# Distances with the prototypes stationary in four column groups, row lengths from the variances, and three of four maxima transfers issued by SyncE

## The chip, the cores and the metric

One core of a Trainium2 chip runs the whole program. The metric is device time in microseconds (us) of one launch; lower is better. The engines are TensorE (PE for its matmuls, PEld for its weight loads), VectorE (DVE), ScalarE (ACT), GpSimd (POOL) and SyncE (SP, which here only issues DMAs). Each has its own instruction stream and runs it in order; they wait for each other through semaphores.

## What is computed

The input is x, eight batches of 512 rows of 256 values. Two layers follow. Layer 0 normalises the rows, runs a recurrence over 512 steps with a small state, and multiplies by a gated cell; layer 1 is where the change lies. Cut to layer 1:

```python
xn = layernorm(x)                                   # rows of 256
k, q, v = heads(xn @ W_key.T), heads(xn @ W_query.T), heads(xn @ W_value.T)   # 16 heads of 16
s = project(softmax(causal(q @ k.T)) @ v)           # 512 x 512 scores for each head
# prototypes: 32 of them, each with a map of rank 16
x2 = sum(xn * xn, axis=1);  p2 = sum(prototypes * prototypes, axis=1)
d2 = x2 + p2 - 2 * xn @ prototypes.T                # squared distances, 512 x 32 for each batch
w  = softmax(-sqrt(max(d2, 0)) / t)
topw, topi = top_k(w, 2);  topw = topw / sum(topw)
out = sum over both: topw * (A[topi] @ (B[topi] @ xn) + bias[topi])
x = x + s * silu(out)
```

## The kernel before

**Batches and stages.** The first 370 us or so are layer 0. After that layer 1 runs batch by batch; one batch takes about 79 us. The sixteen heads are worked in four groups of four, one group g for each of the stages 0 to 3 of batch b. A stage has ten steps k. In each, PE makes the tile of turned scores (`turned`, L1181, L1183, then the mask, L1205), ACT takes its exponentials into an arena (L1570), and PE later multiplies these by the values (`values`, L1219, in four column groups of 32). Between the tiles PE already makes the scores of the next group, `scores(b, g, u)` with u from 0 to 10 (L1163, L1165, L1167), in three PSUM banks in rotation, and DVE takes each one's row maxima (`maxima`, L2027). So a score matmul with u over 2 waits for the maxima of u - 2.

**From maxima to the next stage.** The maxima are turned by PE (`maxima_turn`), copied as bfloat16 by ACT (`maxima_high`, L1506, into `nmh`), and their remainder is taken by DVE (`maxima_low`, L2034, into `nml`). Two DMAs of 4 KB then put both into two rows of the queries' tile `Q6`. ACT issues them (`take_maxima`, L1513, two issues one after the other), at step k = 7 of each stage. PE's first turned tile of the next stage (k = 0) waits for both to land. GpSimd has cleared those rows before (`clear_maxima`).

**What else lies in the stages.** Side work is written by hand onto the steps k (u for DVE). For the next batch, stage 1 has the normalisation, its turning (`normal_turn`), four products for queries and keys (`query_key`, L1074, n = 0 to 3, each with ACT's copy to `QF` and `QB` and DVE's remainders, L1939 and `last`, L1943), and at k = 9 the distances to the prototypes (`distance`, L1083). After them come the maxima's turn and two products of values (L1095), and stage 2 begins. Stage 2 has the low-rank experts of batch b (`experts`, L1141), in PSUM banks 6 and 7. Experts 4 waits until DVE has taken the next batch's distances out of bank 6 (`take_distance`, L1957). Later in stage 2 DVE works these on to distances and weights (`distance` at u = 10, `choose`). Stage 3 has `mix` (for batch b + 2) and the low-rank products of batch b + 1 (`low_rank`, L1108, `low_rank_turn`, L1120, `weights_turn`, L1126), with ACT's copies (`take_low_rank`, L1546, and `take_weights`). Stage 0 has the projection of the batch that ends and the values of the next.

**The distances.** For each of four blocks j of 128 rows and both halves k of the 256 values, the turned rows are stationary (128 columns) and the transposed prototypes `w_pt` (32 columns) move: eight matmuls in the program, which the trace shows as sixteen of 32 columns in float32. The result lies in bank 6 with rows on partitions, as DVE needs it.

**The row lengths.** x2 is the sum of squares of a normalised row. ACT takes it with four activations (`square`, L1526, a squaring with a sum) on the normalised rows in `S1`, two each in steps 0 and 1 of stage 2; the squares themselves go to `SG` and are not read. In the part ahead of the first batch these are `early_square`.

**SyncE.** It carries out, in a written order for each stage, the loads and stores: in stage 0 `load_x1`, `load_operands(b, 3)` and `save_x1(b + 1)`; in stage 1 the loads of rows and gates for b + 2 and `save_operands(b + 1, 0)` (issued when its operands are ready); in stage 2 two more saves and two loads; in stage 3 `load_operands(b + 1, 2)` (L349 issues its parts). Each of these can stand behind a wait, and then everything behind it stands too.

## Time and profile before

| | |
|---|---|
| median of three runs | 1049.03 us (1048.84 to 1051.35) |
| profiled execution, its own time | 1050.28 us |
| span of the profiled execution | 1048.5 us |
| mean granted TensorE clock | 0.985 |
| PE busy | 987.3 us (94%), 7322 matmuls |
| PEld busy | 708.4 us (68%) |
| DVE busy | 502.1 us (48%) |
| ACT busy | 508.0 us (48%) |
| POOL busy | 248.5 us (24%) |
| DMA | 93.83 MB, mean 89 GB/s |

PE is busy nearly all the time, but a busy PE is not PE at its peak: a matmul counts as busy while its instruction runs, also where it runs at half the clock. Idle time is given with what ended it, so a row that ends in `[0.40 <-DVE QF L1939]` means 0.40 us idle ahead of it, ended by DVE's instruction on line 1939 that writes `QF`. The order in which PE, DVE and ACT hand work to each other inside one stage decides which of them is waited for, and this is read in the stages themselves, by time.

### The profile page before, as it was taken

How to read it: one execution, taken by the hardware profiler on the slowest of the kernel's cores; microseconds unless marked ns; L12 is line 12 of the kernel's file. 1: busy time of each engine (PE TensorE's matmuls, PEld its weight loads, DVE VectorE, ACT ScalarE, POOL GpSimd, SP SyncE). 2: the span in 40 equal slices, each digit the busy share in tenths (PEclk: the TensorE clock that was granted, in tenths of full speed). 3: DMA queues.
4: the chain of work that ended last, by engine and by line, in shares of the span. 5: the costliest groups of instructions: out<-in, count | busy, mean ns of one | idle time of the engine just before them, and what ended most of it. 6: DMA issues, size and time to landing. Idle time of an engine off the chain costs nothing.

```text
span 1048.5 us, 21916 instructions
## 1 busy us (share of the span) xinstructions
PE 987.3 (94%) x7322; PEld 708.4 (68%) x7322; DVE 502.1 (48%) x1169; ACT 508.0 (48%) x1378; POOL 248.5 (24%) x261
## 2 busy tenths in 40 slices
PE   6999999999999997899999999999999999999885
PEld 3677777777778874675765765765765766766663
DVE  5032113212224465565665665675675666565541
ACT  3344444444444332465465465465465465454433
POOL 5011111200101013324324315315315314301000
PEclk9999999999999998999999999999999999999989
DMA  7412111203100146251461461362362262234110
GB/s 255 152 67 75 51 59 44 67 32 110 60 30 31 52 151 120 91 133 31 125 167 31 110 179 32 96 182 43 91 182 48 80 190 51 71 107 86 32 42 21
DMA packets 68026, 93.83 MB, mean 89 GB/s; under 512 B 11920, under 2 KB 54416, under 8 KB 67984
## 3 DMA queue, kind: packets, MB, share of 16 engines
q1 hardware_dynamic: 61568, 88.44, 30.0%
q10 hardware_dynamic: 6416, 4.85, 1.5%
q8 instruction: 23, 0.38, 0.2%
q14 instruction: 19, 0.16, 0.0%
HBM read 59.41 MB, written 33.59 MB: 89 GB/s over the span
## 4 chain that ended last, share of the span: by engine, by line
PE 81%; DVE 7%; ACT 4%; issue 3%; DMA 2%; ACTq 1%; POOL 0%; DVEq 0%; POOLq 0%
PE PS L930 26%; PE PS L1219 7%; PE PS L1108 6%; PE PS L1141 5%; PE PS L1074 4%; PE PS L917 4%; PE PS L1163 3%; DVE nm L2027 3%; PE PS L1250 3%; PE PS L1095 3%; PE PS L1183 3%; PE PS L1053 2%; PE PS L1181 2%; PE PS L1165 2%; PE PS L1228 1%
## 5 line engine op out<-in xcount | busy, mean ns | idle before, releaser
L930 PE MATMUL PS<-arena 128*128 128x256 f32 x1024 | 314.0, 421 | 0.0
L2027 DVE TENSOR_REDUCE nm<-PS 128x1 f32<-128x512 f32 (+3 forms) x352 | 206.9, 635 | 89.4 <-PE PS L1167 89.2
L1570 ACT ACTIVATE arena<-PS 128x512 f32<-128x512 f32 x256 | 151.9, 600 | 163.7 <-PE PS L1205 162.3
L1416 ACT ACTIVATE arena<-PS 64x8 f32<-64x8 f32 x512 | 88.1, 172 | 193.3 <-PE PS L917 189.9
L917 PEld LDWEIGHTS PS<-arena 128*72 128x72 f32 x1024 | 129.0, 141 | 69.9 <-ACT arena L1416 6.7
L930 PEld LDWEIGHTS PS<-arena 128*128 128x128 f32 x1024 | 155.6, 192 | 0.0
L917 PE MATMUL PS<-arena 128*72 128x8 f32 x1024 | 122.4, 192 | 0.0
L1790 DVE SCALAR_TENSOR_TENSOR arena<-arena 128x512 f32<-128x512 f32 x16 | 11.1, 694 | 228.0 <-ACT arena L1427 228.0
L1181 PE MATMUL PS<-Q,K 128*128 128x128 bf16 x512 | 98.7, 221 | 11.3 <-ACT arena L1570 6.9
L1183 PE MATMUL PS<-Q,K 98*128 98x384 bf16 (+2 forms) x384 | 97.6, 276 | 0.0
L1163 PE MATMUL PS<-K,Q 96*128 96x256 bf16 (+2 forms) x384 | 90.1, 278 | 7.3 <-DMA K<-qk_d 4.5
L1165 PE MATMUL PS<-K,Q 128*128 128x128 bf16 x512 | 85.2, 224 | 0.6 <-DVE nm L2027 0.6
L1219 PE MATMUL PS<-arena 128*32 128x512 f32 (+3 forms) x1024 | 81.0, 459 | 4.0 <-ACT arena L1565 4.0
L792 POOL MEMSET Q<- 2x2048 bf16 x28 | 50.4, 1799 | 107.4 <-PE PS L1205 107.4
L1181 PEld LDWEIGHTS PS<-Q,K 128*128 128x128 bf16 x512 | 49.9, 100 | 35.6 <-issue 15.5
L1141 PE MATMUL PS<-w_a,arena 128*128 128x256 f32 x256 | 69.3, 394 | 0.0
L1167 PE MATMUL PS<-negmask,identb 128*128 128x38 bf16 (+2 forms) x352 | 67.0, 190 | 0.0
L1108 PE MATMUL PS<-w_b,XT 128*128 128x512 f32 x128 | 64.7, 629 | 2.2 <-DVE arena L2012 0.8
L1219 PEld LDWEIGHTS PS<-arena 128*32 128x32 f32 x1024 | 31.0, 114 | 48.4 <-issue 36.0
L1205 PE MATMUL PS<-negmask_t,identb 128*128 128x76 bf16 (+1 forms) x320 | 61.2, 191 | 0.0
L1427 ACT ACTIVATE arena<-PS,arena 128x256 f32<-128x256 f32 x128 | 59.6, 466 | 0.2
L1183 PEld LDWEIGHTS PS<-Q,K 98*128 98x128 bf16 x384 | 37.6, 98 | 28.4 <-issue 15.6
(245 smaller groups left out, 1519.7 us busy)
## 6 DMA issues: line engine op xcount, KB each, us to landing
qk_d<-QB SPq DMA_DIRECT2D x21, 512.0 KB, 3.2
Q<-qk_d SPq DMA_DIRECT2D x32, 192.0 KB, 3.8
K<-qk_d SPq DMA_DIRECT2D x31, 192.0 KB, 4.2
gt_d<-arena SPq DMA_DIRECT2D x16, 256.0 KB, 2.5
wx_d<-arena SPq DMA_DIRECT2D x16, 256.0 KB, 2.5
XT<-xt_d SPq DMA_DIRECT2D x8, 512.0 KB, 4.6
GT<-gt_d SPq DMA_DIRECT2D x8, 512.0 KB, 6.0
WX<-wx_d SPq DMA_DIRECT2D x8, 512.0 KB, 6.9
```

The costliest lines, as they stand in the source:

```text
L917: pe.matmul(PS[0:WIDE, 7, 0:B], w_ab, HB[:, step], start=True, stop=True).then_inc(c_mm.sem, 1)
L930: mm = pe.matmul(o, lhs, rhs, start=first, stop=last, skip_group_check=True)
L1108: mm = pe.matmul(PS[:, 6, :], XT1[:, k, j * P:(j + 1) * P], w_b[:, k], start=(k == 0), stop=(k == KT - 1))
L1141: pe.matmul(o, HMT[:, r, j * P:(j + 1) * P], w_a[:, r], start=(r == 0), stop=False)
L1163: pe.matmul(PS[:, bank, at:at + w], Q6[0:KS, hd, w:w + P], K6[0:KS, hd, 0:w], start=(e == 0), stop=False)
L1165: pe.matmul(PS[:, bank, at + w:at + w + P], Q6[:, hd, w:w + P], K6[:, hd, w:w + P], start=(i == e == 0), stop=False)
L1181: pe.matmul(PS[:, bank, at:at + P], K6[:, h, k:q], Q6[:, h, k:q], start=first, stop=False)
L1183: pe.matmul(PS[:, bank, at + P:at + P + w], K6[0:KM, h, k:q], Q6[0:KM, h, q:T], start=False, stop=False)
L1219: mm = pe.matmul(PS[32 * j:32 * j + 32, 5, kt * P:T], VA[:, kt, GH * g + j], PR[:, g % 2, j, at:at + w], start=(kt == 0), stop=(kt == NT - 1))
L1416: s_.activation(HB[0:ST, nxt], PS[0:ST, 7, 0:B], ACT.Tanh).then_inc(c_h.sem, 1)
L1570: s_.activation(PR[:, g % 2, j, at:at + T], PS[:, bank, :], ACT.Exp).then_inc(t_e.sem, 1)
L2027: v_.tensor_reduce(nm[:, g, h:h + n, i], PS[:, u % 3, 0:n * (i + 1) * P].rearrange("p (n w) -> p n w", n=n), AX.X, ALU.max, negate=True).t ...
```

## The change

Three parts, told here in the order of the diff's functions.

*Distances.* The prototypes `w_pt` become stationary (32 columns), and the turned rows move, 128 columns for each block j. The four blocks use four column groups of the array and write to four groups of 32 partitions of one 128 x 128 tile of bank 6; the loop over the halves k is now outside. That tile has prototypes on partitions. DVE copies it to SBUF (`keep_distance`, ahead of `last` at the end of stage 1), PE turns it (`distance_turn`, a transpose of 128 x 128 into the next columns of bank 6, at k = 1 of stage 2, ahead of the first expert), and `take_distance` takes the turned tile; it moves from the end of stage 1 to u = 4 of stage 2. The part ahead of the first batch has the same steps.

*Row lengths.* For a row normalised with variance v and factor r = (v + eps)^-0.5, the sum of its squares is D v r r, with D = 256. GpSimd makes v r r by two products of 128 x 4 at the end of `deviations`, and DVE's `distance` brings in the factor -D. ACT's `square` and `early_square` go.

*Transfers.* The two issues for the maxima of groups 1 (in stage 0), 2 (in stage 1) and 0 of the next batch (in stage 3) go from ACT to SP, in a new function `send_maxima` with the same two waits. Those of group 3 (stage 2) and the very first of group 0 stay on ACT.

The diff, without the lines that only declare semaphores and tiles:

```diff
@@ -310,6 +312,8 @@
         v_e = count("v_e", 2)
         d_mm = count("d_mm", 1)
+        d_c = count("d_c", 1)
+        d_t = count("d_t", 1)
         d_v = count("d_v", 14)
         d_p = count("d_p", 1)
@@ -541,10 +545,21 @@
                                  ).then_inc(q_st.sem if late else f_st, 16)
 
+            def send_maxima(b, g):
+                heads = slice(g * GH, (g + 1) * GH)
+                sp.wait_ge(m_a.sem, m_a.at(b, g + 1))
+                hold()
+                sp.wait_ge(m_h.sem, m_h.at(b, g + 1))
+                hold()
+                for row, part_of in ((KS, nmh), (KS + 1, nml)):
+                    sp.dma_start(Q6[row:row + 1, heads, :].rearrange("o h (i q) -> o (h i) q", q=P), part_of[:, g]
+                                 ).then_inc(m_ld[g].sem, 16)
+
             def stage0(b, more, first=False):
                 if not first:
                     load_x1(b - 1, more)
                     load_operands(b, 3, True)
+                send_maxima(b, 1)
                 if more:
                     save_x1(b + 1)
@@ -552,6 +567,7 @@
                     load_rows(b + 2)
                     load_gates(b + 2)
+                send_maxima(b, 2)
                 if more:
                     save_operands(b + 1, 0)
@@ -565,6 +581,7 @@
                 if more:
                     load_operands(b + 1, 2, True)
+                    send_maxima(b + 1, 0)
 
             sp.wait_ge(c_gs.sem, c_gs.at(B // 2 + 1, 0))
...
@@ -776,6 +793,11 @@
                 pool.wait_ge(n_rs.sem, n_rs.at(b, 2))
                 g_.tensor_tensor(mrs[:, of], mrs[:, of], rst[:, of], ALU.mult).then_inc(n_mr.sem, 1)
+                if not start:
+                    pool.wait_ge(d_v.sem, d_v.at(b - 1, 2))
+                g_.tensor_tensor(x2[:, :], mv[:, :, 1], rst[:, :], ALU.mult).then_inc(n_sq.sem, 1)
+                pool.wait_ge(n_sq.sem, n_sq.at(b, 1))
+                g_.tensor_tensor(x2[:, :], x2[:, :], rst[:, :], ALU.mult).then_inc(n_x2.sem, 1)
 
             def roots(b):
@@ -795,7 +817,7 @@
             def stage1(b, more, more2):
                 if more:
-                    clear_maxima(b, 0, (n_mr.sem, n_mr.at(b + 1, 2)))
+                    clear_maxima(b, 0, (n_x2.sem, n_x2.at(b + 1, 1)))
                 if more2:
                     add_final(b + 2)
...
@@ -1078,11 +1100,16 @@
 
                 pe.wait_ge(q_r.sem, q_r.at(b, 3))
-                for j in range(NT):
-                    for k in range(KT):
-                        mm = pe.matmul(PS[:, 6, j * NP:(j + 1) * NP], XT1[:, k, j * P:(j + 1) * P],
-                                       w_pt[:, k], start=(k == 0), stop=(k == KT - 1))
+                for k in range(KT):
+                    for j in range(NT):
+                        mm = pe.matmul(PS[j * NP:(j + 1) * NP, 6, 0:P], w_pt[:, k],
+                                       XT1[:, k, j * P:(j + 1) * P], start=(k == 0), stop=(k == KT - 1))
                 mm.then_inc(d_mm.sem, 1)
+
+            def distance_turn(b):
+
+                pe.wait_ge(d_c.sem, d_c.at(b, 1))
+                pe.transpose(PS[:, 6, P:2 * P], dst_t[:, :], ident[:, :]).then_inc(d_t.sem, 1)
 
             def value(b, p, first):
@@ -1299,6 +1326,8 @@
             def stage2(b, more):
                 side = {0: [lambda: values(b, 1)], 2: [lambda: values_turn(b, 1)]}
+                if more:
+                    side[1] = [lambda: distance_turn(b + 1)]
                 for n in range(8):
                     side.setdefault(1 + n, []).append(lambda n=n: experts(b, n, more))
@@ -1338,6 +1367,7 @@
             distance(0)
             fill(FILL[2])
+            distance_turn(0)
             pe.wait_ge(q_r.sem, q_r.at(0, 4))
             pe.wait_ge(d_v.sem, d_v.at(0, 1))
...
@@ -1475,7 +1505,6 @@
                     act.wait_ge(g_t.sem, g_t.at(b, 1))
                     act.wait_ge(s_p.sem, s_p.at(b, 0))
-                    act.wait_ge(n_x2.sem, n_x2.at(b, 0))
                     s_.activation(SG[:, :, :], WX[:, :, :], ACT.Tanh, scale=0.5).then_inc(g_t.sem, 1)
                 else:
@@ -1518,13 +1547,6 @@
                     act.wait_ge(n_tr.sem, n_tr.at(b, k + 1))
                     s_.copy(XT1[:, k], PS[:, 6 + k, :]).then_inc(n_xt.sem, 1)
-
-            def square(b, half):
-
-                act.wait_ge(n_xn.sem, n_xn.at(b, NT))
-                for j in (2 * half, 2 * half + 1):
-                    s_.activation(SG[:, j], S1[:, j], ACT.Square, accum_out=x2[:, j:j + 1]
-                                  ).then_inc(n_x2.sem, 1)
 
             def take_query_key(b, n):
@@ -1596,7 +1618,7 @@
 
             def stage0(b, more, first=False):
-                side = {6: [lambda: maxima_high(b, 1)], 7: [lambda: take_maxima(b, 1)]}
+                side = {6: [lambda: maxima_high(b, 1)]}
                 if first:
                     side[0] = [lambda: take_low_rank(b, 1)]
@@ -1608,7 +1630,7 @@
 
             def stage1(b, more, first=False):
-                side = {1: [lambda: take_values(b, 0)], 6: [lambda: maxima_high(b, 2)], 7: [lambda: take_maxima(b, 2)]}
+                side = {1: [lambda: take_values(b, 0)], 6: [lambda: maxima_high(b, 2)], 7: []}
                 if more:
                     side[0] = [lambda: normalise(b + 1, NT)]
@@ -1626,8 +1648,6 @@
                         9: [lambda: expert_gate(b, 1)]}
                 if more:
-                    side[0] = [lambda: square(b + 1, 0)]
-                    side[1].append(lambda: square(b + 1, 1))
                     side[8].append(lambda: second_odds(b + 1))
                 if more2:
@@ -1643,7 +1663,6 @@
                 if more:
                     side[6] = [lambda: maxima_high(b + 1, 0)]
-                    side[7] = [lambda: take_maxima(b + 1, 0)]
                     for j in range(NT):
                         side.setdefault(4 + j, []).append(lambda j=j: take_low_rank(b + 1, j))
@@ -1651,14 +1670,6 @@
             act.wait_ge(init, 10)
 
-            def early_square(n):
-                act.wait_ge(n_xn.sem, n_xn.at(0, 2 * (n + 1)))
-                act.wait_ge(s_p.sem, s_p.at(0, n + 1))
-                for j in (2 * n, 2 * n + 1):
-                    s_.activation(SG[:, j], S1[:, j], ACT.Square, accum_out=x2[:, j:j + 1]
-                                  ).then_inc(n_x2.sem, 1)
-
-            early_square(0)
             act.wait_ge(p_hq.sem, p_hq.at(0, 1))
             s_.activation(WX[:, HT:], WX[:, HT:], ACT.Tanh).then_inc(g_t.sem, 1)
@@ -1677,7 +1688,6 @@
                 s_.copy(QB[:, 1, c * KT:(c + 1) * KT, HALF:], QF[:, c * KT:(c + 1) * KT, HALF:]
                         ).then_inc(q_1.sem, 1)
-            early_square(1)
             open_gate(1)
             for half in range(2):
...
@@ -1951,20 +1961,24 @@
                                  ).then_inc(v_e.sem, 1)
 
+            def keep_distance(b):
+                dve.wait_ge(d_mm.sem, d_mm.at(b, 1))
+                v_.tensor_copy(dst_t[:, :], PS[:, 6, 0:P]).then_inc(d_c.sem, 1)
+
             def take_distance(b):
 
-                dve.wait_ge(d_mm.sem, d_mm.at(b, 1))
+                dve.wait_ge(d_t.sem, d_t.at(b, 1))
                 v_.scalar_tensor_tensor(out=dst[:, :, :],
-                                        in0=PS[:, 6, 0:NT * NP].rearrange("p (j n) -> p j n", n=NP),
+                                        in0=PS[:, 6, P:P + NT * NP].rearrange("p (j n) -> p j n", n=NP),
                                         scalar=2.0, in1=p2[:, :].unsqueeze(1).to_broadcast([P, NT, NP]),
                                         op0=ALU.mult, op1=ALU.subtract).then_inc(d_v.sem, 1)
...
             def distance(b):
                 dve.wait_ge(d_v.sem, d_v.at(b, 1))
-                dve.wait_ge(n_x2.sem, n_x2.at(b, NT))
-                v_.tensor_tensor(dst[:, :, :], dst[:, :, :],
-                                 x2[:, :].unsqueeze(2).to_broadcast([P, NT, NP]), ALU.subtract
-                                 ).then_inc(d_v.sem, 1)
+                dve.wait_ge(n_x2.sem, n_x2.at(b, 1))
+                v_.scalar_tensor_tensor(out=dst[:, :, :], in0=x2[:, :].unsqueeze(2).to_broadcast([P, NT, NP]),
+                                        scalar=-float(D), in1=dst[:, :, :], op0=ALU.mult, op1=ALU.add
+                                        ).then_inc(d_v.sem, 1)
                 dve.wait_ge(d_v.sem, d_v.at(b, 2))
                 v_.tensor_scalar(dst[:, :, :], dst[:, :, :], 0.0, None, ALU.min).then_inc(d_v.sem, 1)
@@ -2101,13 +2115,14 @@
                     remainder(b + 1, 2)
                     remainder(b + 1, 3)
+                    keep_distance(b + 1)
                     last(b + 1, 0)
                     last(b + 1, 1)
-                    take_distance(b + 1)
 
             def stage2(b, more):
                 side = {6: [lambda: divide(b, 1)]}
                 if more:
+                    side[4] = [lambda: take_distance(b + 1)]
                     side[10] = [lambda: distance(b + 1)]
                 stage(side, (b, 3))
@@ -2155,6 +2170,7 @@
                 v_.tensor_tensor(QB[:, 2, of, HALF:], QF[:, of, HALF:], QB[:, 1, of, HALF:], ALU.subtract
                                  ).then_inc(q_2.sem, 1)
+            keep_distance(0)
             take_distance(0)
             distance(0)
```

## Rows read from the trace of the kernel before

**Rows 1.** The page's fourth part: shares of the chain of waits by engine

```profile
PE 81%; DVE 7%; ACT 4%; issue 3%; DMA 2%; ACTq 1%; POOL 0%; DVEq 0%; POOLq 0%
```

**Rows 2.** Stretches: us, busy (x instructions) PE, PEld, DVE, ACT, POOL; clock, DMA share, GB/s

```profile
442.86:459.31 16.45, 16.00 (x123) 9.30 (x123) 9.12 (x15) 9.50 (x20) 4.15 (x2) 0.97 0.41 142
...
602.15:619.58 17.43, 17.01 (x123) 9.47 (x123) 10.35 (x18) 9.57 (x20) 4.14 (x2) 0.90 0.53 188
682.36:698.37 16.01, 15.56 (x122) 9.14 (x123) 10.01 (x17) 9.78 (x21) 4.15 (x2) 1.00 0.51 182
761.42:777.44 16.02, 15.57 (x123) 9.14 (x123) 10.01 (x17) 9.76 (x21) 4.15 (x2) 1.00 0.49 176
840.77:858.20 17.43, 17.03 (x123) 9.41 (x123) 10.35 (x18) 9.56 (x20) 4.15 (x2) 0.90 0.53 182
920.97:937.22 16.25, 15.45 (x122) 9.16 (x123) 10.04 (x17) 9.48 (x20) 1.80 (x1) 1.00 0.32 111
```

**Rows 3.** Chain in order of time: start, us, engine and line; passage 682 to 698

```profile
691.97 1.04 ACT QB L1537
...
694.13 1.25 DVE QB L1943 x2
...
696.76 1.21 DVE nm L2027 x2
...
698.01 0.28 PE PS L1163
```

**Rows 4.** Timeline: start, us, line, tiles, count [idle, ended by]; PE

```profile
692.11 1.97 PE L1083 MATMUL PS<-w_pt,XT 128*128 128x32 f32 x16 [0.40 <-DVE QF L1939]
```

**Rows 5.** Stretch of L1219 alone: length, busy (x instructions) PE, PEld; clock, DMA

```profile
736.50:736.84 0.34, 0.34 (x12) 0.13 (x4) 1.00 0.00 0
```

**Rows 6.** Groups by form: line, engine, tiles, count | busy us, mean ns | idle, by whom

```profile
L1219 PEld LDWEIGHTS PS<-arena 128*32 128x32 f32 x1024 | 31.0, 114 | 48.4 <-issue 36.0 <-ACT arena L1565 5.4
...
L1957 DVE SCALAR_TENSOR_TENSOR dst<-PS,p 128x128 f32<-128x128 f32 x8 | 2.3, 284 | 0.0
...
L773 POOL TENSOR_TENSOR mrs<-mv,minus 128x4 f32<-128x4 f32 x7 | 1.4, 202 | 0.0
```

**Rows 7.** Stretch, columns as in group 2: inside a passage of clock 0.90

```profile
614.00:618.00 4.00, 4.00 (x31) 1.51 (x33) 4.00 (x7) 2.33 (x6) 0.00 (x0) 0.57 0.85 296
```

**Rows 8.** Timeline of PE: the end of stage 3, the start of stage 0

```profile
730.89 0.66 PE L1120 MATMUL PS<-ident,QF 128*128 128x128 f32 x4 [0.43 <-ACT arena L1546]
...
731.64 0.30 PE L1126 MATMUL PS<-ident,wm 128*128 128x128 f32 x1
731.78 0.22 PE L1181 MATMUL PS<-Q,K 128*128 128x128 bf16 x1
...
732.96 0.23 PE L1181 MATMUL PS<-Q,K 128*128 128x128 bf16 x1 [0.74 <-ACT arena L1570]
...
734.54 2.36 PE L1219 MATMUL PS<-arena 128*32 128x512 f32 x32 [0.44 <-ACT arena L1565]
```

**Rows 9.** Timeline of ACT: the start of stage 2

```profile
697.75 0.60 ACT L1570 ACTIVATE arena<-PS 128x512 f32<-128x512 f32 x1 [1.16 <-PE PS L1205]
```

**Rows 10.** Timeline of ACT and its queue of issues (ACTq): end of stage 3

```profile
731.09 0.61 ACTq L1513 DMA_DIRECT2D Q<-nml  x1
731.81 0.58 ACT L1546 COPY arena<-PS 128x512 f32<-128x512 f32 x1 [0.48 <-PE PS L1120]
```

**Rows 11.** Timeline of weight loads: the last batch, start of stage 2

```profile
1002.54 0.10 PEld L1181 LDWEIGHTS PS<-Q,K 128*128 128x128 bf16 x1 [2.04 <-DMA Q<-nml]
```

**Rows 12.** DMA issues by tile: count, KB each, median us to landing

```profile
Q<-qk_d SPq DMA_DIRECT2D x32, 128.0 KB, 4.1
...
Q<-nml ACTq DMA_DIRECT2D x32, 4.0 KB, 1.8
```

**Rows 13.** Timeline of DVE: the maxima's remainder in stage 3

```profile
728.72 0.28 DVE L2034 TENSOR_TENSOR nml<-PS,nmh 16x128 bf16<-16x128 f32 x1 [0.98 <-ACT nmh L1506]
```

**Rows 14.** Timeline of SP: its last issue ahead of stage 3's end

```profile
714.72 0.42 SPq L349 DMA_DIRECT2D K<-qk_d  x1
```

## What the change is expected to do to the time

> **What bounds the kernel now.** I read the page's chain first: TensorE (PE) holds 81% of the span [rows 1]. Such a chain says where time lies, not what a shorter PE would give, so I went on to the seven passages from stage 1 into stage 2, where the new distances sit. Each is cut from the start of the first query-key matmul (L1074) to the start of the first expert matmul (L1141), with the busy times and the granted clock of each; six of the seven stand in [rows 2]. The reader is to see three kinds: three passages at full clock take 16.01 to 16.02 us (the one not shown is the third, 16.02 us at 1.00), two at a granted clock of 0.90 take 17.43 us, and the first and last of the seven take 16.45 and 16.25 us. Then I read the chain inside one full-clock passage [rows 3]. Its last part isn't PE: ScalarE's cast L1537, VectorE's two subtractions L1943, its first two maxima of the next stage (L2027), and only then the score matmul at 698.01 that waits for those maxima. So at full clock VectorE ends this passage. Last come the steps whose transfers move: the end of stage 3, and the last batch's stage 1.
>
> **The distances.** Before, sixteen matmuls of 32 columns take 1.97 us on PE, after 0.40 us of waiting for VectorE's remainder [rows 4]. After, they are sixteen of 128 columns in four column groups. The nearest row is L1219 of this kernel, which runs in four groups too: its last eight (four groups, two passes, 128 columns) stand in a stretch of 0.34 us [rows 5] (its count of twelve takes in four earlier ones that end there). Two such stretches are 0.68 us at most, 0.45 us if a pass of four takes a third of it. I take 0.6 us, so PE is done 1.3 us sooner. It also starts up to 0.4 us sooner, because ScalarE no longer stands in two transfer issues ahead of the cast on which that remainder waits. That puts at most 1.7 us in PE's hand.
>
> None of it reaches the end of a full-clock passage. VectorE's part of the chain is the same length as before: the copy of the distances (`keep_distance`) goes in front of `last`, and `take_distance` (284 ns each, L1957 [rows 6]), which stood behind it, goes to stage 2. 0.28 us leaves and 0.28 us comes; I count 0, with bounds of -0.1 and +0.1 us. The first maxima still end at about 698, and PE waits for them. The two issues that leave ScalarE shorten nothing there either, as its next steps on that chain wait for PE's eighth tile.
>
> The two slow passages are another matter. From 614 to 618 us the granted clock is 0.57, a mix of the levels 2.4 and 1.2 GHz [rows 7]; ahead of the fall PE had done what it does in every passage, a wait and the sixteen narrow matmuls. There PE ends the passage, and it costs 17.43 - 16.02 = 1.41 us each time [rows 2]. In place of that stretch comes 0.6 us of wide matmuls and then scores and values. I expect those two falls to go: **-2.8 us**. If they stay, PE's 1.7 us in hand still covers most of the 1.41 us. The passage of 16.25 us loses its 0.2 us, which came from one long issue on ScalarE: **-0.2 us**. The one of 16.45 us starts with the clock already low and keeps its time.
>
> **The turn.** `distance_turn` adds one 128x128 transpose to PE in stage 2, right behind the score matmul of 698.01. The nearest is L1126: it begins at 731.64, and the next matmul at 731.78, so PE is held 0.14 us [rows 8]. The copy that it waits for follows the remainder that ends as L1943 begins, at 694.13, over 3 us earlier [rows 3], so the wait costs nothing; were it late, all of the experts and scores would queue behind it. From here on PE sets stage 2, so this is paid: 7 x 0.14 = **+1.0 us** (0.1 to 0.3 us each). `take_distance` then sits between two maxima of VectorE: 0.28 us, hidden while VectorE runs ahead of the scores, 0.2 us if not.
>
> **The lengths.** Four squares leave ScalarE at the start of stage 2. After the first two ScalarE is idle 1.16 us until PE's tile [rows 9], so their going gives 0; for the second two the bound is 0 to 0.05 us, seven times. In their place POOL gets two products of 128x4; its like, L773, takes 202 ns [rows 6]. They come behind the step that the normalisation waits for. Behind them stand only the clearing of the maxima rows and the next additions, which are read a stage or more later: 0, or 0.5 us later for nobody.
>
> **The transfers.** In stages 0, 1 and 3 two issues go from ScalarE to SyncE (SP). In stage 3 they run until 731.09 + 0.61 = 731.70, and the copy L1546 behind them starts at 731.81 [rows 10]. The transposes that it needs end at 730.89 + 0.66 = 731.55 [rows 8], so it can start 0.21 us sooner with the same 0.05 us of handing over. Behind it follow exponentials and weight copies, all on ScalarE, up to the one that L1219 waits for at 734.54 [rows 8]: 0.21 us x 6 = **-1.3 us**; next late is PE's own turn. In the last of the seven the tail is shorter, and I count nothing (bound -0.2 us). In stage 0 ScalarE is not in the chain: 0. In the last batch's stage 1 PE waits 2.04 us for the transfer [rows 11]. ScalarE began it behind an exponential, about 0.4 us after VectorE's part was there: **-0.4 us** (0 to -0.8).
>
> On SP the two new waits and issues (about 0.6 us each, as L1513 [rows 10]) hold up what stands behind them. In stage 0 that is `save_x1`, about 1 us later; its reader, `load_rows`, also waits for the next stage's normalisation, so nothing moves. In stage 1 it is `save_operands(b + 1, 0)`, which waits for a later cast anyway; in stage 3 only the next stage's loads. The transfers now share SP's queue: 1.8 us to landing on ScalarE's, 4.1 us for SP's operand loads [rows 12]. 2.3 us more would be covered in stages 0 and 1: a batch takes 761.42 - 682.36 = 79 us for forty steps, 2 us a step [rows 2], and two steps lie between the issue and PE's need.
>
> **The sum.** -2.8 - 0.2 + 1.0 - 1.3 - 0.4 = -3.7 us against the profiled execution's own 1050.28 us: 1046.6 us. That execution lies 1.25 us above the median of the three runs and 1.07 us below the highest, about one slow passage either way. If the median run has one slow passage less, 1049.03 - 2.3 = 1046.7 us, the same.
>
> **Rivals.** (1) The clock falls as often as before, elsewhere or in PE's new wait for VectorE: the 2.8 us stay, 1049.4 us. For it: PE is idle for up to 1.7 us more in each passage; against: the work around that wait is dense. (2) VectorE's chain isn't what ends the passage, and PE's gain comes through. If about 1 us of the 1.7 arrives in the five passages that are not slow, 1046.6 - 5 = 1041.6 us. For it: PE's own work in a full-clock passage, 15.56 of 16.01 us, leaves little idle time [rows 2], so VectorE's chain can be ahead only by a little; against [rows 3]. (3) The column groups don't overlap. Then the distances take PE as long as now, the slow passages stay, and 1049.4 us comes out. The Trainium skill has a rule that leads here ("TensorE: Matmul & The Clock Gate", Part 3): weight loads overlap running matmuls only where the row group differs, and these groups share all rows. By that rule sixteen loads would each stand in the way, and the time would be that of this rival. The trace speaks against it: L1219's 1024 loads of 114 ns [rows 6] would be 32 x 0.114 = 3.6 us for a set of 32, and the set takes 2.36 us [rows 8]. (4) Slower: in stage 3 the transfer lands late because it is on SP's queue. VectorE's part is ready at 728.72 + 0.28 = 729.0 [rows 13]; two issues of 0.6 us and 4.1 us put the landing at 734.3, where PE now starts its first tile at 732.96 [rows 8]. With 1.1 us of tile and scores behind it, L1219 would start at 735.4, not 734.3: 7 x 1.1 = 7.7 us, 1054.3 us. It decides once the landing takes over some 3 us. The skill's page "DMA: Bandwidth & Descriptors" (section on queues, rings and completion order) has the rule for it: SP and ScalarE own one row of rings each, and a ring is worked off in order. Against it: SP's last issue ahead of it is at 714.72 [rows 14], with 4.1 us to landing, so ten microseconds before the maxima the queue is empty.
>
> **Chances.** Forecast 0.60, with a spread of about 1.5 us; (1) 0.15; (2) 0.12; (3) 0.05; (4) 0.08. The range leaves out (2) and (4): 1044.4 to 1049.6 us. About 0.3%, 3.1 us, is what a measurement of this kernel can tell from no change: faster means under 1045.9 us. (2) and a third of the forecast lie there: 0.33. (4) is slower: 0.08. The same: 0.59.
>
> **What would show it.** Right: passages all near 16.0 us and at clock 1.00; PE idle ahead of the fourth or fifth score of stage 2, with VectorE's maxima as releaser; the sixteen matmuls in about 0.6 us; stage 2 longer by 0.14 us; the copy L1546 without the wait behind issues. Wrong: passages well under 16 us (2), a clock under 1.00 in them (1), sixteen matmuls over 1.5 us (3), or PE waiting for the maxima's transfers at the start of stage 0 (4). The forecast fails most easily at the two slow passages, as they are most of the sum.

## The result, and the profile after

| | before | after |
|---|---|---|
| median | 1049.03 us (7 runs) | 1044.64 us (7 runs, 1042.14 to 1048.22) |
| ratio of the runs | | 0.9952 (95%: 0.9933 to 0.9971), 5.0 us faster (3.0 to 7.0) |
| profiled execution, its own time and span | 1050.28, 1048.5 us | 1044.50, 1042.5 us |
| mean granted clock of that execution | 0.985 | 0.988 |
| PE, ACT, DVE, POOL busy | 987.3, 508.0, 502.1, 248.5 us | 976.7, 495.5, 503.3, 251.7 us |

The forecast was 1046.6 us, most likely "the same". The time lies just inside the lower end of the range, but below the 1045.9 us from which the prediction counts a kernel as faster: 0.48% (0.29 to 0.67).

First the passages from stage 1 into stage 2 of the changed kernel, by stretch, with the columns of [rows 2] (length, busy times, clock, DMA share, GB/s). L1096 is what L1074 was, L1168 what L1141 was; the edges lie 0.1 to 0.2 us earlier than in [rows 2] at both ends, so lengths compare to 0.02 us. Batches 1, 3, 4 and 6 are shown; the other three have the same length.

```profile
441.71:457.78 16.07, 14.63 (x122) 7.86 (x123) 9.18 (x15) 9.44 (x17) 4.15 (x2) 1.00 0.48 167
...
600.49:616.55 16.06, 14.63 (x125) 7.86 (x123) 10.06 (x18) 9.47 (x17) 4.16 (x2) 1.00 0.51 178
679.24:695.31 16.07, 14.63 (x126) 7.86 (x123) 10.07 (x18) 9.47 (x17) 4.15 (x2) 1.00 0.52 179
...
837.05:853.12 16.07, 14.64 (x125) 7.86 (x123) 10.07 (x18) 9.47 (x17) 4.16 (x2) 1.00 0.52 177
```

All seven are alike and at full clock: PE is busy 0.9 us less than in the full-clock passage of [rows 2] (14.63 for 15.56), and none of it arrives at the end, 16.07 for 16.01. The chain in order of time, as [rows 3], and then PE's timeline, in that same passage:

```profile
690.55 0.05 DVE QF L1949
...
691.16 0.28 DVE dst_t L1966
691.44 0.97 DVE QB L1953
...
693.62 1.29 DVE nm L2041 x2
...
694.96 0.28 PE PS L1190
```

```profile
688.66 0.65 PE L1105 MATMUL PS<-XT,w_pt 128*32 128x128 f32 x16
...
691.07 2.36 PE L1246 MATMUL PS<-arena 128*32 128x512 f32 x32 [0.68 <-ACT arena L1587]
...
694.36 0.34 PE L1190 MATMUL PS<-K,Q 96*128 96x384 bf16 x1 [0.57 <-DVE nm L2041]
...
694.96 0.28 PE L1190 MATMUL PS<-K,Q 96*128 96x256 bf16 x1 [0.19 <-DVE nm L2041]
...
695.17 0.31 PE L1112 MATMUL PS<-ident,dst_t 128*128 128x128 f32 x1
695.31 1.07 PE L1168 MATMUL PS<-w_a,arena 128*128 128x256 f32 x4
```

The sixteen matmuls take 0.65 us for 1.97 [rows 4], and nothing stands ahead of them any more. What PE gained it now waits: 0.68 us for ScalarE's exponential, 0.57 + 0.19 us for VectorE's maxima. The copy (0.28 us) is in VectorE's chain where `take_distance` was. The turn holds PE for 0.14 us (695.17 to 695.31).

At the end of stage 3 (as [rows 8] and [rows 10]; ScalarE's copy, then PE), the copy's wait is 0.25 us for 0.48, and PE's wait ahead of stage 0 is 0.51 us for 0.74:

```profile
728.63 0.59 ACT L1568 COPY arena<-PS 128x512 f32<-128x512 f32 x1 [0.25 <-PE PS L1147]
```

```profile
727.94 0.66 PE L1147 MATMUL PS<-ident,QF 128*128 128x128 f32 x4 [0.43 <-ACT arena L1568]
729.77 0.23 PE L1208 MATMUL PS<-Q,K 128*128 128x128 bf16 x1 [0.51 <-ACT arena L1592]
731.37 2.36 PE L1246 MATMUL PS<-arena 128*32 128x512 f32 x32 [0.44 <-ACT arena L1587]
```

The transfers of the maxima land as fast from SyncE's queue as they did from ScalarE's (1.8 us, [rows 12]). DMA issues by tile, count, KB, median us to landing:

```profile
Q<-nml SPq DMA_DIRECT2D x23, 4.0 KB, 1.8
...
Q<-nml ACTq DMA_DIRECT2D x9, 4.0 KB, 2.1
```

Laid out by stages (each from its first turned matmul, summed over the batches), the two executions differ so:

| where | before, us | after, us | difference |
|---|---|---|---|
| batch 0, stage 1 up to the first query-key matmul | 10.77 | 9.58 | -1.19 |
| the seven passages | 115.44 | 112.47 | -2.97 |
| stage 2 behind them, seven times | 95.22 | 94.42 | -0.80 |
| stage 3, seven times | 147.52 | 146.07 | -1.45 |
| last batch, stages 1 and 2 | 33.27 | 33.13 | -0.14 |
| all the rest of layer 1 | | | +0.1 |

These add up to 6.4 us. Ahead of layer 1's first stage and behind the last stage's start the changed kernel is 0.4 us longer, so the spans differ by 6.0 us.

Between 410 and 990 us the granted clock of before is at 0.50 in three stretches of 3.4 us: 440.3 to 443.7, 614.4 to 617.8 and 853.3 to 856.7. After, there is none.

### The profile page after: what moved, and what is told of

The parts are those of the page before. It is cut to its first block, busy times and chain, and to the rows that moved or that the text cites. A ratio compares the mean times of both kernels' runs of the same rounds, so it can differ in the third digit from the quotient of the medians.

```text
span 1042.5 us, 21936 instructions
## 1 busy us (share of the span) xinstructions
PE 976.7 (94%) x7330; PEld 695.7 (67%) x7330; DVE 503.3 (48%) x1177; ACT 495.5 (48%) x1314; POOL 251.7 (24%) x277
## 4 chain that ended last, share of the span: by engine, by line
PE 80%; DVE 8%; ACT 4%; issue 3%; DMA 2%; ACTq 0%; POOL 0%; DVEq 0%; SPq 0%; POOLq 0%
PE PS L952 26%; PE PS L1135 6%; PE PS L1246 6%; PE PS L1168 5%; PE PS L1096 5%; DVE nm L2041 4%; PE PS L939 4%; PE PS L1190 3%; PE PS L1277 3%; PE PS L1122 3%; PE PS L1210 3%; PE PS L1075 2%; PE PS L1208 2%; PE PS L1192 2%; PE PS L1255 1%
## 5 line engine op out<-in xcount | busy, mean ns | idle before, releaser
L1246 PE MATMUL PS<-arena 128*32 128x512 f32 (+3 forms) x1024 | 78.4, 448 | 8.9 <-ACT arena L1587 8.9
L1168 PE MATMUL PS<-w_a,arena 128*128 128x256 f32 x256 | 69.0, 392 | 0.0
```

Source lines behind the costliest of these rows:

```text
L1168: pe.matmul(o, HMT[:, r, j * P:(j + 1) * P], w_a[:, r], start=(r == 0), stop=False)
L1246: mm = pe.matmul(PS[32 * j:32 * j + 32, 5, kt * P:T], VA[:, kt, GH * g + j], PR[:, g % 2, j, at:at + w], start=(kt == 0), stop=(kt == NT - 1))
```

## The experiments

Each was run five rounds beside the kernel before, in four sets with runs of before of their own (60 in all, medians of 1049.11 to 1050.74 us). So kernels of different sets are compared by their ratios; a difference of two medians holds to 1 or 2 us. First the results together. The clock is the mean over the runs of one kernel; for before it was 0.9854 to 0.9870 by set. The diffs below are cut to the lines that make the edit.

| kernel | median, us | ratio to before (95%) | clock, runs |
|---|---|---|---|
| changed kernel | 1044.64 | 0.9952 (0.9933 to 0.9971) | 0.9884, 7 |
| distances alone | 1047.73 | 0.9976 (0.9965 to 0.9988) | 0.9893, 11 |
| transfers alone | 1044.80 | 0.9958 (0.9943 to 0.9974) | 0.9900, 6 |
| row lengths alone | 1049.03 | 0.9989 (0.9979 to 0.9999) | 0.9872, 11 |
| transfers of stage 1 alone | 1047.03 | 0.9972 (0.9959 to 0.9986) | 0.9888, 12 |
| lengths and transfers | 1044.91 | 0.9952 (0.9933 to 0.9971) | 0.9898, 8 |
| changed, narrow ones put back as well | 1042.55 | 0.9920 (0.9901 to 0.9940) | 0.9897, 6 |
| changed, chain shorter | 1064.32 | 1.0152 (1.0130 to 1.0174) | 0.9778, 5 |
| changed, SyncE's order | 1039.98 | 0.9922 (0.9905 to 0.9939) | 0.9895, 6 |
| both | 1033.30 | 0.9842 (0.9821 to 0.9863) | 0.9892, 5 |
| both, distances narrow | 1035.66 | 0.9870 (0.9855 to 0.9884) | 0.9893, 4 |
| both, casts later | 1028.92 | 0.9810 (0.9795 to 0.9826) | 0.9888, 5 |
| both, casts later, distances narrow | 1035.62 | 0.9859 (0.9836 to 0.9883) | 0.9905, 4 |

### The three parts, each alone

**Distances alone**: the kernel before with these lines of the change.

```diff
+mm = pe.matmul(PS[j * NP:(j + 1) * NP, 6, 0:P], w_pt[:, k],
+               XT1[:, k, j * P:(j + 1) * P], start=(k == 0), stop=(k == KT - 1))
+side[1] = [lambda: distance_turn(b + 1)]
+keep_distance(b + 1)
 last(b + 1, 0)
 last(b + 1, 1)
-take_distance(b + 1)
+side[4] = [lambda: take_distance(b + 1)]
```

> Only the distances part of the change on the kernel before (prototypes stationary, the copy, the turn, the later take of the distances); squares and transfers stay with ScalarE. Theory 'clock': the narrow matmuls ahead of the falls of the granted clock are what brings these about, so no passage from stage 1 into stage 2 has a clock under 0.99, the mean clock rises by 0.003 to 0.005, and the time falls by two or three falls of 1.3 us less 0.07 us for each of seven passages: 2 to 3.5 us faster than before. Rival 'chance': falls come and go from run to run with either form, the mean clock is as before, and the time is within 0.7 us of before. Rival 'TensorE sets the passage': 5 us faster or more, passages under 15.5 us.

2.5 us faster (1.3 to 3.7). Its third passage by stretch, and PE's timeline of the fourth:

```profile
601.01:617.08 16.07, 14.70 (x126) 7.87 (x123) 10.06 (x18) 10.78 (x24) 4.15 (x2) 1.00 0.50 177
```

```profile
689.97 0.65 PE L1086 MATMUL PS<-XT,w_pt 128*32 128x128 f32 x16 [0.40 <-DVE QF L1950]
```

Six passages of 16.06 to 16.07 us and a last one of 16.23, all at clock 1.00, though the 0.40 us of waiting ahead of the matmuls is still there. "TensorE sets the passage" falls; "clock" holds in its number (whether narrowness alone is the cause comes below).

**Transfers alone**: `send_maxima` on SyncE in stages 0, 1 and 3, `take_maxima` gone from ScalarE there.

```diff
+send_maxima(b, 1)
+send_maxima(b, 2)
+send_maxima(b + 1, 0)
-side = {6: [lambda: maxima_high(b, 1)], 7: [lambda: take_maxima(b, 1)]}
+side = {6: [lambda: maxima_high(b, 1)]}
-side = {1: [lambda: take_values(b, 0)], 6: [lambda: maxima_high(b, 2)], 7: [lambda: take_maxima(b, 2)]}
+side = {1: [lambda: take_values(b, 0)], 6: [lambda: maxima_high(b, 2)], 7: []}
-side[7] = [lambda: take_maxima(b + 1, 0)]
```

> Only the transfers part on the kernel before: the maxima of groups 0, 1 and 2 are sent by SyncE. Theory: stage 3 is 0.2 us shorter in each of seven batches and the last batch's stage 1 0.4 us, so 1.7 us faster; the narrow matmuls stay, so the clock falls as often as before. Rival: most of the change's 5 us came from transfers that land sooner (fewer waits of TensorE for them), so 3 us or more faster. Rival: the gain in stage 3 needs the distances part as well, 0 to 0.5 us.

4.4 us faster (2.7 to 6.0), nearly as much as the whole change. Stage 3 is 0.2 us shorter in six of the seven batches (21.10 us for 21.33), as forecast. But its passages are all of 15.99 to 16.00 us at clock 1.00 too, with the narrow matmuls; the third of them:

```profile
600.94:616.94 16.00, 15.53 (x124) 9.11 (x122) 9.99 (x18) 10.25 (x22) 4.16 (x2) 1.00 0.53 177
```

The forecast of 1.7 us was too small. The first rival has the number (3 us or more) but not the reason: the transfers land as before (1.7 us for 1.8), and what changed is the clock.

**Row lengths alone**: GpSimd's products for ScalarE's squares.

```diff
-side[0] = [lambda: square(b + 1, 0)]
-side[1].append(lambda: square(b + 1, 1))
+g_.tensor_tensor(x2[:, :], mv[:, :, 1], rst[:, :], ALU.mult)
+g_.tensor_tensor(x2[:, :], x2[:, :], rst[:, :], ALU.mult)
```

> Only the row lengths on the kernel before: GpSimd's two products in place of ScalarE's four squares. Theory: nothing waits for ScalarE at the start of stage 2, so 0 us, at most 0.35 us faster. Rival: the four squares hold up the exponentials of stage 2 by 0.1 to 0.2 us in each batch, 0.7 to 1.4 us faster. Rival: the products delay the clearing of the maxima rows and with it a stage, 1 us or more slower.

1.2 us faster (0.1 to 2.2). Its profile shows nothing that would give it: layer 1, from its first turned matmul to the last batch's stage 3, takes 608.68 us for 608.88, and two of its passages still stand at 0.90:

```profile
521.92:539.37 17.45, 17.05 (x125) 9.38 (x122) 10.32 (x19) 8.82 (x16) 4.15 (x2) 0.90 0.53 182
839.70:857.09 17.39, 16.99 (x125) 9.35 (x122) 10.32 (x19) 8.75 (x16) 4.16 (x2) 0.90 0.54 188
```

Beside the transfers, the lengths add nothing (0.9952 for 0.9958). Whether they are worth something alone stays open.

### Which part keeps the clock up

**Transfers of stage 1 alone.**

```diff
+send_maxima(b, 2)
-side = {1: [lambda: take_values(b, 0)], 6: [lambda: maxima_high(b, 2)], 7: [lambda: take_maxima(b, 2)]}
+side = {1: [lambda: take_values(b, 0)], 6: [lambda: maxima_high(b, 2)], 7: []}
```

> On the kernel before, the transfers of group 2 alone (stage 1) are sent by SyncE; those of groups 0, 1 and 3 stay with ScalarE, and the distances stay narrow. What is asked: why the transfers alone gave 4.4 us where 1.7 were counted. Theory 'less idle, fewer falls': without the two issues ScalarE's cast comes sooner, TensorE's 0.40 us of waiting ahead of the narrow matmuls goes, and the granted clock falls less often though the matmuls are as narrow as before: mean clock 0.989 to 0.991, 2 to 3.5 us faster than before. Rival 'stage 3': the gain is all in stage 3 and the last batch, so this kernel is 0.4 us faster with the clock as before (0.986). Either way stages 3 are as long as before.

2.9 us faster (1.5 to 4.3). Two of its passages, by stretch, and PE's timeline of the sixteen matmuls in the second:

```profile
601.73:617.73 16.00, 15.52 (x125) 9.11 (x122) 10.00 (x18) 10.25 (x22) 4.16 (x2) 1.00 0.49 176
680.78:696.77 15.99, 15.51 (x124) 9.09 (x122) 9.99 (x18) 10.24 (x22) 4.16 (x2) 1.00 0.52 178
```

```profile
690.10 1.94 PE L1094 MATMUL PS<-w_pt,XT 128*128 128x32 f32 x16
```

The matmuls are as narrow as before, but PE no longer waits ahead of them: its waits for VectorE's remainder, 3.1 us in seven passages before, are gone. Two issues that stood ahead of one cast on ScalarE had made that wait. Of seven passages, only the first, which comes right behind a fall at 439.8 us, is under full clock (0.98).

**Lengths and transfers**, the changed kernel without its distances.

```diff
-mm = pe.matmul(PS[j * NP:(j + 1) * NP, 6, 0:P], w_pt[:, k],
-               XT1[:, k, j * P:(j + 1) * P], start=(k == 0), stop=(k == KT - 1))
+mm = pe.matmul(PS[:, 6, j * NP:(j + 1) * NP], XT1[:, k, j * P:(j + 1) * P],
+               w_pt[:, k], start=(k == 0), stop=(k == KT - 1))
-distance_turn(b + 1)
-keep_distance(b + 1)
```

> The changed kernel without its distances part: row lengths and transfers as changed, distances narrow as before. Theory 'either of the two keeps the clock up': the distances part adds nothing to the transfers, so this is within 1 us of the changed kernel, 4 to 6 us faster than before. Rival 'the distances carry the gain in the whole': 1.7 to 2.5 us faster than before only. Rival 'the distances cost': this is faster than the changed kernel by 0.5 us or more, as VectorE's copy and TensorE's turn (0.07 us in each passage) come with nothing back.

The same ratio as the changed kernel, to the fourth digit, with an interval of 2 us either way. Where the transfers have moved, the distances part adds nothing measurable.

**Narrow ones put back as well**, on the changed kernel:

```diff
+for j in range(NT):
+    for k in range(KT):
+        pe.matmul(PS[:, 6, 2 * P + j * NP:2 * P + (j + 1) * NP], XT1[:, k, j * P:(j + 1) * P],
+                  w_pt[:, k], start=(k == 0), stop=(k == KT - 1))
 for k in range(KT):
     for j in range(NT):
         mm = pe.matmul(PS[j * NP:(j + 1) * NP, 6, 0:P], w_pt[:, k],
```

> The changed kernel with the sixteen narrow matmuls put in once more, ahead of the wide ones, into unused columns of the same bank; their result is not read. Theory 'idle time, not narrowness': TensorE's wait for VectorE behind them (0.76 us) and for ScalarE's exponential (0.68 us) take up most of the 1.8 us that they last, so passages grow by 0.4 us or less and the clock is no lower than the changed kernel's 0.988: 0 to 3 us slower than the changed kernel. Rival 'narrow matmuls bring the clock down': the clock falls in two or more of the seven passages, mean clock 0.985 or less, 3 to 8 us slower than the changed kernel.

Not slower: its ratio's interval reaches from under that of the changed kernel into it, so whether it is faster stays open. L1105 are the added narrow matmuls, L1109 the wide ones. Groups by line (tiles, count | busy us, mean ns | idle before), and one passage by stretch:

```profile
L1105 PE MATMUL PS<-w_pt,XT 128*128 128x32 f32 x128 | 15.5, 275 | 0.0
...
L1109 PE MATMUL PS<-XT,w_pt 128*32 128x128 f32 x128 | 5.2, 279 | 0.0
```

```profile
681.47:697.54 16.07, 16.07 (x142) 9.66 (x139) 10.07 (x18) 8.85 (x16) 4.15 (x2) 1.00 0.52 179
```

15.5 us of added matmuls in all, PE busy without a gap, and the passage is as long as without them: 16.07 us. PE had all that time in hand. Nor do narrow matmuls by themselves bring the clock down.

Over all profiles the count is clear. Only the kernel before and the one with the row lengths alone have both PE's wait and the narrow matmuls behind it: four of their fourteen passages stand at 0.90. Of the 84 passages of the other twelve kernels none does. (The first passage stands at 0.95 to 0.98 where a fall near 440 us, from ahead of it, reaches in.) So the falls go with the two together. Why they come in some passages and not in others with the same work, these runs don't show.

### What ends the passage, and a faster kernel

**Chain shorter**, on the changed kernel:

```diff
 remainder(b + 1, 2)
+keep_distance(b + 1)
 remainder(b + 1, 3)
-keep_distance(b + 1)
-last(b + 1, 0)
-last(b + 1, 1)
+side[2] = [lambda: last(b + 1, 0)]
+side[3] = [lambda: last(b + 1, 1)]
```

> The changed kernel with VectorE's chain at the end of stage 1 made shorter: the copy of the distances goes ahead of the remainder for the fourth product, where VectorE is idle 2.3 us, and the two last subtractions go behind the third and fourth maxima of stage 2. Theory 'VectorE ends the passage, TensorE has time in hand': TensorE's idle 0.57 and 0.19 us ahead of the fourth and fifth scores goes, each passage is 0.7 us shorter, and the time is 4 to 5 us under that of the changed kernel (about 1040 us). Rival: the subtractions only move the wait to later scores of stage 2, within 1 us of the changed kernel. Rival: the operands' stores and loads come late for stage 3, slower than the changed kernel.

The passages did shrink, from 16.07 to 14.98 us, so VectorE did end them. And yet the kernel is some 20 us slower than the changed one (1.0152 for 0.9952). A passage by stretch, PE's timeline at the start of the stage 3 behind it, stretches from 712 us on, and the DMA issues of `nml` on ScalarE's queue:

```profile
686.41:701.39 14.98, 14.30 (x126) 7.81 (x123) 9.26 (x18) 8.79 (x16) 4.15 (x2) 1.00 0.47 168
```

```profile
717.12 0.23 PE L1208 MATMUL PS<-Q,K 128*128 128x128 bf16 x1 [2.51 <-DMA Q<-nml]
```

```profile
712.00:714.00 2.00, 2.00 (x14) 1.69 (x13) 0.84 (x3) 1.26 (x4) 0.20 (x1) 1.00 1.01 172
714.00:716.00 2.00, 0.61 (x7) 0.33 (x5) 1.28 (x7) 1.92 (x3) 1.14 (x1) 1.00 0.91 168
716.00:718.00 2.00, 0.88 (x8) 0.58 (x9) 0.79 (x2) 0.43 (x1) 0.66 (x1) 0.90 1.02 193
718.00:720.00 2.00, 2.00 (x14) 0.77 (x16) 1.74 (x3) 1.20 (x2) 0.72 (x1) 0.50 0.99 189
```

```profile
Q<-nml ACTq DMA_DIRECT2D x9, 4.0 KB, 4.7
```

The last subtractions feed the operand stores, behind which SyncE's loads stand; these came some 3 us later in the stage and now run while group 3's maxima go out. The DMA engines are full (share 1.01, 0.91, 1.02), and the 4 KB issued by ScalarE take 4.7 us (median) for 2.1. PE waits 2.51 us, and right behind the wait the clock goes to 0.50, so stage 3 is 1.6 us longer too (22.70 us for 21.10). The rival "loads come late" has the sign, but the loads weren't late for their own readers: they hurt another transfer.

These transfers stand in ScalarE's own queue, so it isn't order within a queue that delays them. The Trainium skill ("DMA: Bandwidth & Descriptors", on queues, rings and completion order) says that each DMA engine goes round the queues that have work for it, a whole packet from one before the next. The share of 1.01 and the 4.7 us agree with it.

**Both**: the shorter chain, and SyncE sends group 3's maxima between the loads of groups 0 and 1.

```diff
 load_operands(b + 1, 0, True)
-load_operands(b + 1, 1, True)
+send_maxima(b, 3)
...
+load_operands(b + 1, 1, True)
 load_operands(b + 1, 2, True)
```

> The shorter chain of the run before (copy of the distances ahead of the fourth remainder, last subtractions behind the maxima), and now SyncE sends the maxima of group 3 too, between the loads of group 0 and those of group 1, which go to stage 3. Theory 'the transfers of group 3 stood behind the loads': the wait of 2.5 us at the start of stage 3 goes, the 1.09 us of the passages stays won, so 1037 to 1040 us, and the falls of the clock in stage 3 go with the wait. Rival 'contention, not order': the loads' own packets fill the DMA engines at that time, the wait stays over 1 us, 1050 us or more. Rival: the loads of group 1 come late for stage 0, a wait for operands there.

1033.30 us, 3.7 us under the forecast's better end. The wait at the start of stage 3 is gone from all batches, and with it the slow clock there; stage 2 behind the passage is 13.06 us every time (13.15 to 14.51 in the changed kernel). SyncE issues the two transfers at 699.01 and 699.61 us, between the loads, when the DMA engines have little to do (share 0.16 and 0.05), and they land in 1.7 and 1.8 us (medians):

```profile
699.00:700.00 1.00, 1.00 (x8) 0.80 (x6) 0.02 (x1) 0.47 (x1) 0.94 (x1) 1.00 0.16 16
700.00:701.00 1.00, 1.00 (x9) 0.82 (x8) 0.76 (x2) 0.38 (x2) 0.00 (x0) 1.00 0.05 8
```

So both theories have a part: it was contention, and the order takes it away.

**SyncE's order** without the shorter chain (the diff above, on the changed kernel):

> The changed kernel with only SyncE's order of the 1033 us kernel: group 3's maxima are sent by SyncE between the loads of group 0 and of group 1; VectorE's chain as in the changed kernel. Theory 'two gains': the waits at the start of stage 3 go (0 to 1.3 us each) and stage 2 is 0.3 us shorter where none stood, while the passages stay at 16.07 us: 2 to 4 us under the changed kernel, so 1041 to 1043 us. Rival 'order carries all': near 1034 us. Rival 'chain carries all': as the changed kernel, 1044.6 us.

4.7 us under the changed kernel by the medians, 3.1 us by the ratios (0.9922 for 0.9952); the passages stay at 16.06 to 16.07 us behind the first, and stage 2 behind them loses 2.8 us in all (91.6 for 94.4). "Two gains" holds. So the order carries 3 to 5 us, and the chain the other 7 to 8 us (0.9842 for 0.9922; 1033.30 for 1039.98 us), close to 7 x 1.09 = 7.6 us.

**Both, casts later** on ScalarE:

```diff
-side[8] = [lambda: middle(b + 1, 0), lambda: take_query_key(b + 1, 3)]
-side[9] = [lambda: middle(b + 1, 1)]
+side[8] = [lambda: take_query_key(b + 1, 3)]
+side[9] = [lambda: middle(b + 1, 0), lambda: middle(b + 1, 1)]
```

> The kernel of 1033 us (shorter chain, group 3's maxima between the operand loads) with ScalarE's two casts of the remainders (L1559 of the changed kernel) both behind the exponential that the values L1246 wait for, and so the last product's cast ahead of them. Theory: TensorE's wait of 0.68 us ahead of the values goes in seven passages, and the time is 4 to 5 us under 1033 us. Rival: the casts then hold up the next exponentials and VectorE's last subtractions, and the 0.68 us come back ahead of the turned tiles of stage 2: within 1 us of it. Rival: operands reach their stores later, and stage 3's scores or the transfers of group 3 wait again: slower.

4.4 us more by the medians, 3.4 by the ratios: 1028.92 us, 20 us (18 to 22) under the kernel before. By stretch, PE has no gap left in the passage:

```profile
670.95:685.18 14.23, 14.23 (x126) 7.81 (x123) 9.30 (x18) 8.64 (x16) 4.15 (x2) 1.00 0.46 164
```

**What the wide distances are worth then.** Both kernels were run with the narrow distances, without copy and turn.

```diff
-keep_distance(b + 1)
-distance_turn(b + 1)
 side[4] = [lambda: take_distance(b + 1)]
```

> The 1033 us kernel with the distances as in the kernel before: narrow matmuls, no copy and no turn, the take of the distances at the fifth maxima of stage 2. Theory 'the wide distances pay only once VectorE's chain is short': TensorE now ends the passage and pays 1.97 us for the narrow ones against 0.51 + 0.14 us for wide ones and turn, so each passage is 0.9 to 1.3 us longer than 14.98 us and the time is 6 to 9 us over 1033 us. Rival 'the distances part is worth nothing in either place': within 1.5 us of it.

> The 1029 us kernel (both reorderings) with the distances narrow as before. In the run of the 1033 us kernel the narrow form cost only 0.20 us in a passage, as a wait of 0.68 us for ScalarE's exponential stood behind the wide matmuls there and was filled by the narrow ones. Theory: with that wait gone the narrow matmuls have nothing to fill, passages stay at 15.18 us against 14.23 us, and the time is 5.5 to 7 us over 1029 us: 1034 to 1036 us. Rival: another wait fills it, 1031 us or less.

In the first pair the narrow form costs 2.4 us (1035.66 for 1033.30, with ratios whose intervals overlap) and 0.20 us a passage, much less than the 6 to 9 us expected: the narrow matmuls ran while PE would else have waited 0.68 us for ScalarE. In the second, with that wait gone, they cost 6.7 us by the medians (1035.62 for 1028.92) and 5.1 by the ratios. The passage of the last kernel, by stretch:

```profile
675.64:690.82 15.18, 15.18 (x124) 9.05 (x122) 9.02 (x17) 8.49 (x16) 4.16 (x2) 1.00 0.50 178
```

15.18 - 14.23 = 0.95 us a passage, 7 x 0.95 = 6.7 us.

## Why the prediction was right or wrong

**The sign was right, and most of the places; the size was too small.** 3.7 us off the profiled execution were forecast, 5.8 us came there and 5.0 us (3.0 to 7.0) in the runs. The interval takes in 3.7 us, so the sum alone isn't refuted, but the call "the same" missed. That it came this near is partly luck: for its largest term the runs show a second owner, which it had put at nothing.

**VectorE ends a full-clock passage**: right. PE's gain does not arrive (16.07 for 16.01 us), rival (2) falls, and the run with a shorter chain shows it directly by 1.09 us. The sixteen matmuls took 0.65 us for 0.6 forecast. Rival (3) falls with that: sixteen loads of 114 ns [rows 6] one after the other would be 1.8 us. Its rule is that of the Trainium skill ("TensorE: Matmul & The Clock Gate", Part 3), that a weight load overlaps running matmuls only where the row group differs. The measured 0.65 us decides against it here.

**The two slow passages, -2.8 us**: this is the step that failed, not in size (1.34 us each in the profile) but in its reason and its owner. The forecast put them down to the distances. But they went with the stage 1 transfers alone, with the matmuls as narrow as ever, and with the distances alone, with the wait as long as ever; with both, nothing is added. PE's wait and the narrow matmuls had to come together (four of fourteen passages with both, none of 84 without). The forecast had seen that ScalarE's two issues cause the wait ("starts up to 0.4 us sooner") and had counted nothing for it.

**The transfers, -1.7 us**: mis-sized by that. Alone they gave 4.4 us; those of stage 1 alone gave 2.9 us, where nothing was counted but the last batch. The 1.3 us of stage 3 came as 1.45 us, by the path named (the copy's wait 0.23 us shorter). The last batch gave 0.14 us where 0.4 were counted: its stage 1 is 0.39 us shorter, its stage 2 0.25 us longer. The passage of 16.25 us lost its 0.2 us by the path named: it stays with the distances alone (16.23 us) and goes with the transfers alone (15.99 us). Rival (4) falls: 1.8 us to landing.

**"The passage of 16.45 us keeps its time"**: wrong. It lost 0.42 us, and the stretch ahead of it 1.19 us, as the fall at 440 us didn't occur. That fall comes and goes over the profiles of these kernels with no part of the change (it is there with stage 1's transfers alone, with the narrow ones put back and with SyncE's order, and absent with the distances alone and with the transfers alone), so these 1.6 us are put down to chance.

**The turn, +1.0 us**: 0.14 us held, but the passage grew by only 0.07 us, since VectorE's chain from the remainder to the second maxima became 0.07 us shorter (4.43 to 4.36 us): 0.5 us.

**The lengths, 0**: the profile of the lengths alone agrees (608.68 us for 608.88); the 1.2 us of its runs (0.1 to 2.2) stays unexplained.

**Not foreseen**: 0.8 us in stage 2 behind the passages, at transfers that the change doesn't touch, group 3's (waits of 0.90, 0.28, 0.38 and 0.77 us before, 1.26, 0.17 and 0.17 after). Summed over the seven batches these waits are 1.5 to 2.1 us in the three profiles with wide distances and the old order on SyncE and VectorE, and 2.2 to 3.1 us in the five with narrow ones; so they vary by execution, but part of the 0.8 us may belong to the distances. The runs don't settle it. With the 1.6 us of the fall at 440 us, this is more than the 2.1 us by which the profile beat the forecast.

**Chances.** The falls were the largest term of the sum and the least certain. Over the 60 runs of before the mean clock was 0.9860, after 0.9884; within those 60 runs, 0.001 more clock goes with 0.60 us less. So the clock accounts for about 0.0024 x 600 = 1.4 us of the 5.0 (an estimate from those runs), the issues in stage 3 for 1.45 us; the rest, about 2 us, is within the interval and isn't settled. Rival (1), falls as often as before, didn't come in the profile, where no fall stands between 410 and 990 us, but it was the right worry: some runs of the changed kernel have a clock of 0.987, as many of before have.

## What to carry to other kernels

Before a gain in the clock is credited to an edit, look for every edit that removes the idle time ahead of the fall, a DMA issue on another engine among them: such gains overlapped here (2.5 and 4.4 us alone, 5.0 together), they didn't add. Work taken from an engine that isn't the last link gives time in hand, and pays only once the last link is shortened; here the same wide matmuls were worth nothing beside the moved transfers, some 2.4 us once VectorE's chain was shorter, and 5 to 7 us once PE had no other wait there. And a chain made shorter shifts the transfers behind it: check which small transfer now meets the large ones.

## What the runs showed of the hardware

Sixteen added matmuls in each of seven passages and ahead of the first batch, 15.5 us of PE in all, made the kernel no slower, and the clock stayed at 1.00 in six of the seven passages (0.98 in the first, which begins inside a fall). Sixteen matmuls of 128 columns in four column groups, with a weight load of 110 ns each, took 0.65 us. A 4 KB transfer, 1.7 to 2.5 us to landing otherwise, took 4.3 to 4.7 us (medians) where the DMA engines' share was at 1.01, though its queue held only the two of its kind. PE's wait of 2.3 to 2.7 us there was followed by 3.4 us at a granted clock of 0.50 in each of the batches 1 to 6 of that profile, but not in batch 0, whose wait was 3.4 us.
